# A one-level Strassen product for h times W2 in a graph-convolution kernel

## The edit

```diff
--- before.py
+++ after.py
+RT = NT // 2
+KT = MT // 2
+RH, NH = RT * P, D // 2
+PRODUCTS = ("B11", "B21", "T4", "T2", "T3", "T1", "B22")
...
+SQW_AT = {0: range(0, 4), 1: range(4, 8), 2: range(8, 12), 3: range(12, 20), 4: range(20, 24), 5: range(24, 28)}
+W2_AT = {6: range(0, 6), 7: range(6, 12), 8: (12, 13), 9: (14, 15), 10: (16, 17), 11: (18, 19)}
+
+NZ = 7 * RT
+M_KEPT = (0, 2)
+SUMS_AT = {5: (2,), 6: (3,), 7: (4,), 8: (5,)}
...
+T_AT = {n: [("G" if a == "G" else "S4" if a == "S" else a, i) for a, i in v] for n, v in {
+    10: (("T3", 0), ("T3", 1), ("G", 0)), 11: (("T3", 2), ("S", 0)), 12: (("T3", 3), ("G", 1)),
+    13: (("T3", 4), ("S", 1)), 14: (("T3", 5), ("G", 2)), 15: (("S", 2), ("T1", 0), ("T1", 1)),
+    16: (("G", 3), ("T1", 2)), 17: (("S", 3), ("G", 4), ("T1", 3)), 18: (("S", 4), ("T1", 4)),
+    19: (("G", 5), ("T1", 5)), 20: (("S", 5), ("B22", 0)), 21: (("B22", 1),), 22: (("B22", 2),),
+    23: (("B22", 3),), 24: (("B22", 4),), 25: (("B22", 5),)}.items()}
...
-        loads += [("split", "W2", k, 0, D) for k in range(MT)]
         loads += [("sq", "Wpd", k, 0, PD) for k in range(FT)]
         loads += [("sq", "W", k, 0, D) for k in range(FT)]
+        loads += [("split", "B11", k, 0, NH) for k in range(KT)]
+        loads += [("split", "B21", k, 0, NH) for k in range(KT)]
+        loads += [("split", a, k, 0, D) for k in range(KT) for a in ("T2", "T4")]
+        loads += [("split", a, k, 0, n) for a, n in (("T3", D), ("T1", D), ("B22", NH)) for k in range(KT)]
...
-            gp.wait_ge(S_["t1_lo"], 3 * FT)
+            gp.wait_ge(S_["spilled"], 16)
+            gp.wait_ge(S_["t1_mm"], FT)
+            for h in range(2):
+                gp.memset(hT[h][:, :, N:NT * P], 0.0).then_inc(S_["h_edge"], 1)
+
+            def pair(k):
+
+                m = part_rows("T4", k)
+                even, odd = loaded(gp, w2_load("T2", k)), loaded(gp, w2_load("T4", k))
+                t2, t4 = w2_value(w2_load("T2", k)), w2_value(w2_load("T4", k))
+                glink(gp.tensor_tensor(t2, even[:, 0:NH], t2, ALU.subtract))
+                glink(gp.tensor_tensor(t2[0:m], t2[0:m], t4[0:m], ALU.add))
+                gp.tensor_tensor(t4[0:m], t2[0:m], odd[0:m, 0:NH], ALU.subtract).then_inc(S_["w2_mixed"], 1)
+
+            def difference(a, k):
+
+                m = rows(2 * k + 1, MID) if a == "T3" else P
+                b = loaded(gp, w2_load(a, k))
+                if m < P:
+                    glink(gp.tensor_scalar(b[:, 0:NH], b[:, 0:NH], -1.0, None, ALU.mult))
+                    ins = gp.tensor_tensor(b[0:m, 0:NH], b[0:m, NH:D], b[0:m, 0:NH], ALU.add)
+                else:
+                    ins = gp.tensor_tensor(b[:, 0:NH], b[:, NH:D], b[:, 0:NH], ALU.subtract)
+                ins.then_inc(S_["w2_mixed"], 1)
+
+            def whole(o, k, c):
+
+                gp.tensor_tensor(o, hT[0][:, k, c:c + RH], hT[1][:, k, c:c + RH], ALU.add).then_inc(S_["s_read"], 1)
+
+            def read_tile(k):
+
+                gp.wait_ge(S_["h_lo"], 3 * (2 * k + 2))
+                if k >= 2:
+                    gp.wait_ge(S_["s_lo"], s_at(3, k - 2))
+                a11, a21, a22 = s_temp[3 * (k % 2):3 * (k % 2) + 3]
+                whole(a21, 2 * k, RH)
+                whole(a22, 2 * k + 1, RH)
+                whole(a11, 2 * k, 0)
+
+            def read_a12(k):
+
+                gp.wait_ge(S_["s_lo"], s_at(4, k - 2) if k >= 2 else s_at(3, KT - 2))
+                whole(s_temp[k % 2], 2 * k + 1, 0)
+
+            glink = Link(gp, "link_t")
+            for k in range(4):
+                pair(k)
+            gp.wait_ge(S_["h_edge"], 2)
+            gp.wait_ge(S_["t1_val"], 3 * FT)
+            gp.wait_ge(S_["h_mm"], MT)
+            read_tile(0)
+            read_tile(1)
+            pair(4)
+            read_tile(2)
+            pair(5)
+            for k in range(3, KT):
+                read_tile(k)
+            for k in range(KT):
+                if k < KT // 2:
+                    difference("T3", 2 * k)
+                    difference("T3", 2 * k + 1)
+                else:
+                    difference("T1", 2 * k - KT)
+                    difference("T1", 2 * k - KT + 1)
+                read_a12(k)
+            gp.wait_ge(S_["s_lo"], len(S_ORDER))
...
+            def sums_of(k):
+
+                a11, a21, a22 = s_temp[3 * (k % 2):3 * (k % 2) + 3]
+                dve.wait_ge(S_["s_read"], 3 * k + 2)
+                V.tensor_tensor(a22, a21, a22, ALU.add).then_inc(S_["s_sum"], 1)
+                dve.wait_ge(S_["s_read"], 3 * k + 3)
+                V.tensor_tensor(a21, a11, a21, ALU.subtract).then_inc(S_["s_sum"], 1)
+                dve.wait_ge(S_["s_sum"], 3 * k + 2)
+                V.tensor_tensor(a11, a22, a11, ALU.subtract).then_inc(S_["s_sum"], 1)
+
+            def last_sum(k):
+
+                v = s_temp[k % 2]
+                dve.wait_ge(S_["s_read"], 3 * KT + k + 1)
+                link(V.tensor_tensor(v, v, hT[0][:, 2 * k, 0:RH], ALU.subtract))
+                V.tensor_tensor(v, v, hT[1][:, 2 * k, 0:RH], ALU.subtract).then_inc(S_["s_sum"], 1)
+
+            def s_lo(s, k):
+
+                value, hi, lo, _ = s_places(s, k)
+                dve.wait_ge(S_["s_hi"], s_at(s, k))
+                V.tensor_tensor(lo, value, hi, ALU.subtract).then_inc(S_["s_lo"], 1)
+
+            sums_of(0)
+            s_lo(1, 0)
+            sums_of(1)
+            s_lo(1, 1)
...
+            split_lo(w2_load("T2", 4))
+            split_lo(w2_load("T4", 4))
+
+            def z_sum(n, a, b, op):
+
+                q = conversion(n)
+                if q >= 2:
+                    dve.wait_ge(S_["z_lo"], q - 1)
+                V.tensor_tensor(val[:, q % 2, :], a, b, op).then_inc(S_["z_sum"], 1)
+
+            def z_lo(n):
+
+                q = conversion(n)
+                j, t = z_tile(n)
                 m = rows(t, N)
-                for j in range(2):
-                    i = 2 * t + j
-                    dve.wait_ge(S_["z_hi"], i + 1)
-                    V.tensor_tensor(z[1][0:m, t, j * 512:(j + 1) * 512], val[0:m, i % 2, :],
-                                    z[0][0:m, t, j * 512:(j + 1) * 512], ALU.subtract).then_inc(S_["z_lo"], 1)
+                dve.wait_ge(S_["z_hi"], q + 1)
+                V.scalar_tensor_tensor(z[0:m, j, t, 1, :], val[0:m, q % 2, :], zcoef[0:m, t:t + 1],
+                                       z[0:m, j, t, 0, :], ALU.mult, ALU.subtract).then_inc(S_["z_lo"], 1)
+
+            for n in range(RT, NZ):
+                g, r = divmod(n, RT)
+                b = bank[n % 6][:, :]
+                u2, u3 = z_acc[:, 1, r, :], z_acc[:, 1, RT + r, :]
+                if n == RT:
+                    for s, k in ((2, 0), (3, 0), (2, 1), (3, 1)):
+                        s_lo(s, k)
+                elif n - 4 in range(2, KT):
+                    for s in (1, 2, 3):
+                        s_lo(s, n - 4)
+                if g != 2:
+                    dve.wait_ge(S_["z_mm"], n + 1)
+                if g == 1:
+                    dve.wait_ge(S_["z_kept"], r + 1)
+                    z_sum(n, b, u2, ALU.add)
+                elif g == 3:
+                    V.tensor_tensor(u2, b, u2, ALU.add).then_inc(S_["z_part"], 1)
+                elif g == 4:
+                    if r == 0:
+                        dve.wait_ge(S_["s_lo"], s_at(3, KT - 1))
+                    V.tensor_tensor(u3, b, u2, ALU.add).then_inc(S_["z_part"], 1)
+                    dve.wait_ge(S_["z_part"], RT + r + 1)
+                    dve.wait_ge(S_["z_kept"], RT + r + 1)
+                    z_sum(n, u3, z_acc[:, 0, RT + r, :], ALU.subtract)
+                elif g == 5:
+                    z_sum(n, b, u3, ALU.add)
+                    V.tensor_tensor(u2, b, u2, ALU.add).then_inc(S_["z_part"], 1)
+                elif g == 6:
+                    dve.wait_ge(S_["z_part"], 2 * RT + r + 1)
+                    z_sum(n, b, u2, ALU.add)
+                for k in SUMS_AT.get(n, ()):
+                    sums_of(k)
+                if n == 6:
+                    split_lo(w2_load("T2", 5))
+                    split_lo(w2_load("T4", 5))
+                for a, k in T_AT.get(n, ()):
+                    if a == "G":
+                        last_sum(k)
+                    elif a == "S4":
+                        s_lo(4, k)
+                    else:
+                        split_lo(w2_load(a, k))
+                if g not in (2, 3):
+                    z_lo(n)
...
+                for k in SQW_AT.get(mt, ()):
+                    square(s2[k])
+                if mt == 2:
+                    act.wait_ge(S_["stage_sq"], squares[s2[MT - 1] + 1])
                     add_up(W2_, w2_ss).then_inc(S_["norm_in"], 1)
                     noted("norm_in", 3)
-                if mt == 6:
+                if mt == 5:
                     norm(3, W2_, W2_ + 1)
                     act.wait_ge(S_["w2_scaled"], 1)
-                for k in W2_AT.get(mt, ()):
-                    act.wait_ge(S_["h_mm"], k)
```

(206 more changed lines are left out.)

70 lines of the change are left out of this document (42 added, 28 removed).

## The program it belongs to

```python
def _gcn_conv(x, W, b, src, dst, inv_sqrt_deg, n_nodes):
    h = x @ W
    norm = inv_sqrt_deg[src] * inv_sqrt_deg[dst]
    msg = h[src] * norm[:, None]
    return jax.ops.segment_sum(msg, dst, num_segments=n_nodes) + b

# x: (1250, 1024), 40000 edges and one loop per node, W1: (1024, 1500), W2: (1500, 1024)
h = _gcn_conv(layernorm(x), W1, b1, src, dst, inv_sqrt_deg, n)
h = relu(h)
x = x + _gcn_conv(h, W2, b2, src, dst, inv_sqrt_deg, n)
x = x + ffn(layernorm(x))          # base product with W, projection, four experts
```

## The kernel as it stood

| what | value |
|---|---|
| time, median of 3 | 778.58 us |
| the profiled execution: its own time, its span | 779.62 us, 777.8 us |
| mean granted TensorE clock, share of full speed | 0.959 |
| busy in the span: TensorE | 719.9 us (93%) |
| VectorE | 320.8 us (41%) |
| ScalarE | 306.2 us (39%) |
| GpSimd | 108.0 us (14%) |
| chain that ended last: TensorE, VectorE, ScalarE, DMA | 69%, 11%, 7%, 6% |

### One profiled run, no edit

How to read it: one execution, slowest core, us unless ns; L and a number is a source line. 1 busy time by engine, 2 the same in 40 slices (tenths; PEclk the granted TensorE clock), 3 DMA queues, 4 the chain that set the end, 5 groups by cost and what they waited for, 6 DMA issues and landing times.

```text
span 777.8 us, 11006 instructions
## 1 busy us (share of the span) xinstructions
PE 719.9 (93%) x4182; PEld 399.0 (51%) x4182; DVE 320.8 (41%) x720; ACT 306.2 (39%) x606; POOL 108.0 (14%) x136
## 2 busy tenths in 40 slices
PE   3487789999799999999999999999899999999997
PEld 2466565555345555556444444454455577444443
DVE  7487552334551111334120001007777658942222
ACT  5466562664457565566331134111233244100000
POOL 1259850000000000000000000006600010300000
PEclk9797868999899999999999999999999999999999
DMA  4400002253441322042100122007111031011111
GB/s 141 192 4 4 4 3 86 83 164 102 119 144 60 104 69 87 3 147 97 32 18 27 54 82 82 15 0 265 48 42 43 2 126 47 1 55 54 55 55 48
DMA packets 20269, 53.75 MB, mean 69 GB/s; under 512 B 4151, under 2 KB 6967, under 8 KB 20208
## 3 DMA queue, kind: packets, MB, share of 16 engines
q1 hardware_dynamic: 18256, 46.40, 18.4%
q0 software_dynamic: 1952, 6.49, 2.2%
HBM read 47.52 MB, written 5.12 MB: 68 GB/s over the span
## 4 chain that ended last, share of the span: by engine, by line
PE 69%; DVE 11%; ACT 7%; DMA 6%; issue 4%; POOL 2%; SPq 0%; POOLq 0%; ACTq 0%; DVEq 0%
PE psum L1679 20%; PE psum L1656 18%; PE psum L1769 11%; PE psum L1707 8%; DMA stage<-in_W 4%; PE psum L1532 4%; PE psum L1453 2%; PE psum L1492 2%; DVE arena L840 2%; ACT junk L1256 2%; ACT arena L1138 2%; DVE arena L992 2%; DMA arena<-arena 1%; ACT arena L1253 1%; PE psum L1699 1%
## 5 line engine op out<-in xcount | busy, mean ns | idle before, releaser
L1679 PE MATMUL psum<-arena 128*128 128x512 f16 (+1 forms) x720 | 155.9, 379 | 0.0
L1656 PE MATMUL psum<-arena 128*128 128x417 f16 (+3 forms) x864 | 154.6, 340 | 1.3 <-DVE arena L861 1.3
L1656 PEld LDWEIGHTS psum<-arena 128*128 128x128 f16 (+1 forms) x864 | 85.9, 100 | 69.3 <-DVE arena L861 2.2
L1679 PEld LDWEIGHTS psum<-arena 128*128 128x128 f16 (+1 forms) x720 | 72.3, 101 | 82.6
L1769 PE MATMUL psum<-arena 128*128 128x512 f16 (+1 forms) x480 | 106.5, 382 | 0.7 <-DVE arena L1009 0.7
L1453 PE MATMUL psum<-adj,arena 128*128 128x417 f16 (+3 forms) x480 | 91.6, 352 | 4.5 <-DVE val L855 4.5
L1707 PE MATMUL psum<-arena,adj 128*128 128x512 f16 (+3 forms) x400 | 88.4, 381 | 0.0
L1769 PEld LDWEIGHTS psum<-arena 128*128 128x128 f16 (+1 forms) x480 | 48.5, 101 | 57.1 <-issue 2.2
L1453 PEld LDWEIGHTS psum<-adj,arena 128*128 128x128 f16 (+1 forms) x480 | 47.7, 100 | 45.7 <-issue 5.6
L918 DVE TENSOR_TENSOR arena<-val,arena 128x512 f16<-128x512 f32 (+1 forms) x20 | 13.9, 693 | 127.6 <-ACT arena L1334 127.6
L580 POOL TENSOR_TENSOR arena<-arena,row_bc 128x1024 f32<-128x1024 f32 (+1 forms) x10 | 23.1, 2338 | 301.5 <-DMA arena<-in_x 301.5
(11 more groups left out here) (247 smaller groups left out, 677.1 us busy)
## 6 DMA issues: line engine op xcount, KB each, us to landing
stage<-in_W SPq DMA_DIRECT2D x32, 384.0 KB, 3.1
stage<-in_W SPq DMA_DIRECT2D x22, 512.0 KB, 3.3
arena<-in_x SPq DMA_DIRECT2D x18, 512.0 KB, 7.2
stage<-in_WT SPq DMA_DIRECT2D x12, 512.0 KB, 3.6
out<-arena POOLq DMA_DIRECT2D x9, 512.0 KB, 2.9
stage<-in_WpdT SPq DMA_DIRECT2D x16, 135.5 KB, 2.3
adj<-in_WT SPq DMA_DIRECT2D x4, 512.0 KB, 3.9
arena<-arena SPq DMA_DIRECT2D x60, 4.0 KB, 1.8
```

The costliest lines, as they stand in the source:

```text
L1656: ins = T.matmul(bank[3 * (mt % 2) + j][0:m, 0:n], w1_slot[mt][:, wp, k, 0:m], t1T[tp][:, k, n0:n0 + n], start=(k == 0 and q == 0), stop=( ...
L1679: ins = T.matmul(bank[2 * (t % 3) + j][0:m, :], hT[hp][0:K, k, t * P:t * P + m], w2_slot[k][0:K, wp, j * 512:(j + 1) * 512], start=(k == 0 ...
```

## Timing with the edit

Slower: a run takes 3.4% more time than it did.

The kernel with the change takes 805.18 us (median of 4 runs, 803.91 to 806.02) against 778.9 us before: a ratio of 1.0337, 95% interval 1.0315 to 1.0359. It is slower by 26 us; 12 us less than before had been forecast. The profiled execution took 805.98 us, its span is 804.2 us.

The account below looks back on a forecast made before the run. The prediction took TensorE to set the time where the change acts: 778.6 us, less 19.4 for fewer matmuls, plus 3.3 for the norm wait, 1 for the clock and 3 for the last W2 sums, gives 766.5 us, range 760 to 776.

Parts of the forecast that it names:

- Both are busy, so they overlap: Product of h with W2: about 100 us of VectorE and 56 us of GpSimd fit side by side within some 136 us.
- the operation that priced VectorE's work: Added work in the product with W2: 0.69 us for 512 columns on VectorE, about 100 us in all.
- a rival: Product with W2: VectorE and GpSimd exclude each other, outlast the products, kernel ends near 788 us; chance of slower 0.10.
- The count of matmuls: Product of h with W2: 630 matmuls in place of 720, at 0.216 us each, 19.4 us less.
- The wait for the norm of h: After the product's first tile, ending near 376.6: TensorE waits about 3.3 us for ScalarE's sum, ready at 379.64.
- The clock: At TensorE's wait for the norm of h: its clock may dip, 1 us allowed.
- The last sums of W2: Before the third product, near 415 us: GpSimd's reads, VectorE's sums and the scale chain crowd; 3 us allowed.
- The six banks: Product with W2: banks used in turn let an eviction come five tiles, 19 us, late, hiding most added work.

Follow-up runs that it names:

- run 19: Not a follow-up run: words of "may run 19 us late", where run is a verb and 19 us is how late an eviction may be.

## Review

### Why the prediction was wrong

**The main cause.** Forecast were 766.5 us, measured 805.2. The 90 matmuls fewer save what was forecast, but two costs of making the factors of the seven products, the sums of quarters of h and of W2, eat 40 us. First, W2 comes in 42 loads, 12 before, through two staging buffers. With these loads left out the kernel took 785.4 us in place of 805.2. Second, VectorE's operations with two operands in SBUF wait while GpSimd reads its own. With each of GpSimd's sums replaced by fills that last as long but read almost nothing it took 790.1 us, with that and without the loads 764.9 us. Below, the h stage is the one that makes h, the z stage the product of h with W2.

**"Both are busy, so they overlap": the step that failed.** The forecast let about 100 us of VectorE and 56 us of GpSimd run side by side in the z stage, because both had been busy in two slices of the kernel before, 0.7 and 0.6 of the time. But a busy share holds the time in which an instruction is blocked, and so it was in the first of these slices (start us, us, in the kernel before):

```profile
532.12 13.87 POOL L580 TENSOR_TENSOR arena<-arena,row_bc 128x1024 f32<-128x1024 f32 x6 [301.53 <-DMA arena<-in_x]
...
532.64 0.15 DVE L823 TENSOR_SCALAR small<-small 128x1 int32<-128x1 int32 x1
532.83 1.66 DVE L818 TENSOR_SCALAR small<-small 128x2 f32<-128x2 f32 x1
534.52 2.27 DVE L819 TENSOR_SCALAR small<-small 128x2 int32<-128x2 int32 x1
536.83 2.27 DVE L821 TENSOR_SCALAR small<-small 128x2 int32<-128x2 int32 x1
539.14 2.26 DVE L823 TENSOR_SCALAR small<-small 128x2 int32<-128x2 int32 x1
```

Four operations on two columns (the forecast cites one of them as on one column) make up 8.5 of VectorE's 13.7 busy us there. With the change, such an operation took 0.17 us at 562.13 us, before a sum of GpSimd began at 562.44 us, and 2.27 us at 562.54 us, beside it.

And the operation that priced VectorE's work, 0.69 us for 512 columns, was measured while GpSimd did nothing. In the changed kernel the sums S1 to S3, of 640 columns, took 1.5 to 1.9 us in the mean, and 0.83 us beside GpSimd's fills; the operations with one operand in PSUM kept their 0.68 to 0.69 us. VectorE was busy 130.6 us of the z stage where about 100 had been counted; with fills and without the loads it was 97.3. The forecast named a rival: the two engines exclude each other and the kernel ends near 788 us. It had the mechanism; the changed kernel without the loads, where the collision alone is left, took 785.4 us.

The Trainium skill states this rule in "SBUF — State Buffer", section "Who interferes with whom": an instruction of VectorE with two inputs in SBUF contends with one of GpSimd that reads SBUF, not with one that only writes it. The traces agree in both halves: 2.01 us beside a sum, 0.83 us beside a fill, for the same operation.

**What had no term at all: the loads.** The forecast looked at the z stage alone. The h stage, 155.9 us before, took 170.3 us. ScalarE's evictions of h stood in its program behind splits (a factor is cut in a high and a low part) that waited for loads (13.4 us between 320 and 387 us) and for GpSimd's sums in the staging buffers (10.9 us), and TensorE waited 9.8 us for these evictions. Without the loads the stage took 159.2 us; with the loads kept and GpSimd's sums cut to 32 columns, still 168.2 us. Of the 3.3 us that are left without the loads, TensorE's rows show waits for ScalarE of 0.6, 1.0 and 1.9 us ahead of the seventh, eighth and ninth of twelve tiles, behind the squares of the later weights that the change moved there; that part was read, not tested.

**The count of matmuls: right.** Forecast were 630 matmuls at 0.216 us, 19.4 us less. Without the loads and with GpSimd's sums cut to 32 columns, the z stage took 139.8 us: 136.5 for the matmuls and 3.3 for a wait. With fills in place of the sums it took 142.3 us: 138.3 for the matmuls and 3.9 for waits. That these kernels end at 765.3 and 764.9 us, so near the forecast, is in part luck: their h stage was 4 to 5 us longer than before, what follows the z stage 5 to 6 us shorter, and no term stood for either.

**The wait for the norm of h: right in mechanism, too small in size.** TensorE computes this norm after its first tile and was to wait about 3.3 us for ScalarE's sum (the two times that the forecast names lie 3.0 us apart). In the changed kernel it waited 6.2 us, because the last two splits stand ahead of that sum in ScalarE's program and waited for a load and for GpSimd; without the loads it is 3.3 us.

**The clock: 1 us allowed, 9.2 us measured.** The 630 matmuls were busy 145.6 us, where the rate of before gives 136.4. TensorE stood still for the 6.2 us of this wait and for 7.8 us further on; the granted clock was 0.50 in the 4 us behind the first and 0.53 behind the second, that is the lower level of 1.2 GHz. Over the whole stage it was 0.94, against 0.99 with fills and without the loads.

**The last sums of W2: 3 us allowed, 7.8 us measured.** The forecast saw a crowd of VectorE and GpSimd ahead of the third product and allowed 3 us. TensorE waited 7.8 us there for the last split of T2 and T4, and 7.4 us without the loads; with fills, the loads kept, it waited 0.6 us. So this wait is the collision's.

**The six banks: no cover for factors.** That an eviction may run 19 us late was to hide most of the added work. With fills and without the loads no eviction held TensorE; in the changed kernel evictions cost it 8.2 us (3.0, 4.6 and 0.6). But banks only cover what is taken from a product. What TensorE waited for most, 11.1 us, was the split of a factor, which no bank covers. With the 6.2 us for the norm these are 25.5 us of waits, and with 145.6 us of matmuls they are nearly all of the stage's 171.7 us.

### What to carry to other kernels

Fewer matmuls pay only if what prepares their factors fits beside them, and that is read engine by engine in the stage before, too: count the loads, and for each staging buffer the whole round of load, every engine that works in it, and the next load. Price an operation of VectorE from a row with the same places of its operands and the same neighbour on GpSimd; if both read SBUF, add their times, or let GpSimd's part only write, or take one operand from PSUM. A sum of busy shares above one is no proof that two engines work at the same time.

### What the runs showed of the hardware

- A VectorE operation can wait behind several of GpSimd's in a row: one whose like took 0.75 us in the median, begun at 428.27 us, ended at 434.08 us, 0.55 us after the last of three sums that GpSimd had run back to back.
- GpSimd suffers too: its sums of 640 columns took 1.39 us at best, 1.8 to 2.0 us beside VectorE's, and once 3.2 us.
- One GpSimd fill of 640 f32 columns took 0.63 us, and VectorE's sums beside such fills kept their 0.83 us.
- Two operands in SBUF are not the only case: VectorE's TENSOR_SCALAR on 128x2, with one such operand, took 0.17 us alone and 2.27 us beside a sum of GpSimd; on 128x1 it took 0.15 us beside such a sum too.
